# A causal attention's head loop: the next pair's transposes at other steps, the scores for the maximum later

### What is the reference?

```python
q = _l2norm(q) * scale * qn_g
k = _l2norm(k) * scale * kn_g
scores = jnp.einsum('bhqd,bhkd->bhqk', q, k) * dh ** (-0.5)
scores = jnp.where(causal, scores, jnp.finfo(scores.dtype).min)
attn = jax.nn.softmax(scores, axis=-1)
o = jnp.einsum('bhqk,bhkd->bhqd', attn, v)
```

### What does the change do?

`SIDES_AT` tells at which step of the loop which groups of transposes are issued, `PIECES_AT` the same of the pieces of plain scores, `PEAK_AT` after which step's pieces the maximum of the row is taken, and `ROWS_AT` at which step the three row products and ScalarE's copies of them stand. Before, the six groups went in twos at steps 0, 2 and 4; now one each at 0, 1, 2, 4, 5 and 7. The pieces stood at steps 2 to 11 and now stand at 6 to 16, for odd and even heads alike. The row's maximum goes from step 11 to 16 and the row products from 18 to 19. The steps of the inversions (`DIVIDE_AT`) stay.

```diff
-SIDES_AT = {0: (0, 1), 2: (2, 3), 4: (4, 5)}
-PIECES_AT = {2: (0, 1), 4: (2, 3), 5: (4, 5), 6: (6, 7), 7: (8, 9), 8: (10, 11), 9: (12, 13), 10: (14, 15), 11: (16, 17)}
+SIDES_AT = {0: (0,), 1: (1,), 2: (2,), 4: (3,), 5: (4,), 7: (5,)}
+PIECES_AT = {6: (0,), 8: (1, 2), 9: (3, 4), 10: (5, 6), 11: (7, 8), 12: (9, 10), 13: (11, 12), 14: (13, 14), 15: (15, 16), 16: (17,)}
 SETS = 3
-PEAK_AT = 11
-ROWS_AT = 18
+PEAK_AT = 16
+ROWS_AT = 19
 TAKE_AT = (5, 13, 1)
 DIVIDE_AT = (7, 15, 3)
```

### What did one profiled run look like?

How to read it: one execution, slowest core, us unless ns; L and a number is a source line. 1 busy time by engine, 2 the same in 40 slices (tenths; PEclk the granted TensorE clock), 3 DMA queues, 4 the chain that set the end, 5 groups by cost and what they waited for, 6 DMA issues and landing times. The chain is left out here.

```text
span 2051.3 us, 22307 instructions
## 1 busy us (share of the span) xinstructions
PE 1730.4 (84%) x6956; PEld 1233.0 (60%) x6956; DVE 837.3 (41%) x1594; ACT 564.6 (28%) x1118; POOL 371.3 (18%) x430
## 2 busy tenths in 40 slices
PE   4777499889989896988999778999748998679997
PEld 2333244547567464766776547889634755368896
DVE  6888532242111136154555213443511225543333
ACT  5521111011101102345555413334212022134431
POOL 6999000200000001331122101111000000021110
PEclk9999699999999998988998988999869999879998
DMA  2122201000000002000000121110040000110001
GB/s 57 20 45 46 75 1 41 16 26 0 21 22 2 4 1 92 21 0 1 1 1 1 53 59 42 41 41 0 21 140 5 26 1 0 42 42 33 29 20 50
DMA packets 71781, 58.47 MB, mean 29 GB/s; under 512 B 41977, under 2 KB 54139, under 8 KB 71693
## 3 DMA queue, kind: packets, MB, share of 16 engines
q1 hardware_dynamic: 71693, 57.32, 9.6%
HBM read 39.69 MB, written 5.12 MB: 22 GB/s over the span
## 5 line engine op out<-in xcount | busy, mean ns | idle before, releaser
L1677 PE MATMUL ps<-mix_y,mix_split 128*128 128x416 f32 (+1 forms) x1152 | 225.3, 356 | 15.6 <-POOL mix_split L1713 15.6
L1677 PEld LDWEIGHTS ps<-mix_y,mix_split 128*128 128x128 f32 x1152 | 219.4, 191 | 20.7 <-issue 16.6
L1677 PE MATMUL ps<-mix_split,mix_hid 128*125 128x512 f32 x960 | 225.4, 394 | 0.0
L1677 PEld LDWEIGHTS ps<-mix_split,mix_hid 128*125 128x125 f32 x960 | 177.9, 185 | 43.6
L235 POOL TENSOR_SCALAR local_hot<-iota,lcol 125x125 bf16<-125x125 int16 x280 | 184.1, 677 | 17.6 <-POOLq L123 17.6
L247 DVE TENSOR_SCALAR code_hot<-iota,gcol 125x500 bf16<-125x500 int16 x450 | 151.3, 405 | 36.1 <-PE ps L274 30.0
L1780 DVE SCALAR_TENSOR_TENSOR x<-ps,mix_coef,x 125x512 f32<-125x512 f32 x160 | 120.0, 750 | 88.7 <-PE ps L1677 88.7
L1775 DVE TENSOR_TENSOR mix_hid<-mix_gelu,mix_hid 128x416 fp32r<-128x416 f32 (+1 forms) x96 | 57.0, 593 | 194.7 <-ACT mix_hid L1764 194.7
L1713 POOL TENSOR_TENSOR mix_split<-mix_raw,mix_split 128x1024 fp32r<-128x1024 f32 x32 | 76.0, 2398 | 331.7 <-ACT mix_split L1753 331.7
L1395 PE MATMUL ps<-attention_probs,attention_v 125*128 125x250 f32 (+3 forms) x352 | 133.0, 461 | 0.5
L1761 ACT ACTIVATE mix_gelu<-ps,mix_b 128x416 f32<-128x416 f32 (+1 forms) x96 | 58.5, 609 | 261.0 <-PE ps L1677 261.0
(11 more groups left out here) (356 smaller groups left out, 2564.1 us busy)
## 6 DMA issues: line engine op xcount, KB each, us to landing
mix_raw<-in_L_ffn_W SPq DMA_DIRECT2D x16, 512.0 KB, 4.8
mix_raw<-in_L_ffn_w SPq DMA_DIRECT2D x16, 512.0 KB, 4.6
adj<-counts SPq DMA_DIRECT2D x25, 244.1 KB
layer_rev<-layer_scratch SPq DMA_DIRECT2D x20, 218.8 KB
graph_w<-in_L_gnn_Ws_neigh SPq DMA_DIRECT2D x3, 1024.0 KB, 5.4
graph_w<-in_L_gnn_Ws_self SPq DMA_DIRECT2D x3, 1024.0 KB, 6.6
x<-in_x SPq DMA_DIRECT2D x1, 2240.0 KB
kept_x<-x SPq DMA_DIRECT2D x1, 2240.0 KB
```

The lines of the kernel that those rows point to most:

```text
L1677: ins = nc.tensor.matmul(ps, l, r, start=(k == 0), stop=(k == len(pairs) - 1))
```

### How fast was the old version?

| | |
|---|---|
| median of 3 runs | 2050.18 us (2046.77 to 2053.41) |
| the profiled execution's own time | 2053.02 us |
| its span | 2051.3 us |
| TensorE busy | 1730.4 us, 84% |
| VectorE, ScalarE, GpSimd busy | 41%, 28%, 18% |
| 932 to 961 us, most of head 0 (head 1 is prepared) | TensorE 28.80 of 29.00 us, VectorE 10.56, granted clock 0.95 |
| 961 to 990 us, most of head 1 (head 2 is prepared, with transposes) | TensorE 24.06 of 29.00 us, VectorE 19.93, granted clock 0.88 |

### What was expected?

The prediction took TensorE to set the pace in the head loop, without slack behind new waits. Some 11 us gained against 22 us of new waits adds 11 us: 2061 us, within 2045 to 2073.

### What happened to the run time?

Change in run time: +1.1%.

| | before | after |
|---|---|---|
| median | 2050.18 us | 2073.72 us (2064.9 to 2074.68) |
| ratio | 1 | 1.0108 (95% interval 1.0081 to 1.0135) |
| the profiled execution's own time | 2053.02 us | 2071.11 us |
| loop of the heads (first to last weighing product) | 932.3 to 1160.6, 228.3 us | 926.2 to 1176.2, 250.0 us |

The account below looks back on a forecast made before the run.

Parts of the forecast that it names:

- waits for the low parts of the transposes vanish: Head loop, three odd heads: nearly all of TensorE's 8.4 us of waiting for VectorE's low parts was expected to go.
- waits for a bank held by a maximum halve: Head loop, three odd heads: about half of TensorE's 4.7 us of waiting for a bank was expected to go.
- diagonal too late, seven heads, with the reciprocal of step 15 in three: Before the row products: TensorE waits about 1 us in seven heads; the reciprocal adds about 10 us over three odd heads.
- copies of the row no longer covered: After the row products: copies take 1.5 us, one step of 0.75 us does not cover them, another 0.75 us a head.
- lower clock: TensorE after waits: the lower clock falls away in some places and comes in others; left at zero.
- The late chain: Steps 15 to 19: reductions, row's maximum and GpSimd's diagonal take about 4 us, against about 3.0 us of TensorE's work.
- The strongest case for the other side: Steps 12 to 16 stretch until diagonal and row are ready; 13.1 us of waits vanish, 2036 us; faster by over 0.3%: 0.15.

### Why the prediction had the side right and the size half

The forecast was 11 us slower; measured were 1.0108 times the time before, some 22 us, of which the loop of the heads shows 21.7 (228.3 to 250.0 us). The median, 2073.72 us, lies 0.7 us above the upper end of the forecast's range, 2073; 1.0108 times 2050.18 us, about 2072, lies just inside. That it came so near is owed to the width of the range: the sum itself had half of the change.

The main cause: two reciprocals of VectorE, 3.27 us each, stand in heads 1, 3 and 5, the odd heads that prepare a next one, in front of maxima of scores that TensorE waits for. With both put behind the row's maximum, and nothing else of the schedule changed but GpSimd's order of division and diagonal, the loop fell from 250.0 to 215.9 us and the kernel took 0.9966 times the time before. Of the 34.1 us of loop between the two, 16.9 us are waiting and 17.2 us are products that take longer at the lower clock. Without the two in the way the moved steps gain: the loop is 12.4 us shorter than in the trace of the kernel before.

Term by term, in the loop (us; the measured change is that of the two traces):

| step of the forecast | forecast | measured |
|---|---|---|
| waits for the low parts of the transposes vanish | -8.4 | -8.2 |
| waits for a bank held by a maximum halve | about -2.4 | +4.9 |
| diagonal too late, seven heads, with the reciprocal of step 15 in three | +17 | +17.5 |
| copies of the row no longer covered | +5 | +1.7 |
| lower clock | 0 | +6.0 |
| sum | +11 | +21.7 (rounding, and short gaps that no wait names) |

- **The late chain was right, almost to the microsecond.** Maximum, diagonal and row products moved to steps 16 to 19 made TensorE wait 1.14 to 1.18 us in even heads and 4.29 to 4.30 us in the three odd ones; the difference, 3.1 us, is the reciprocal of 3.27 us in between. With that reciprocal alone moved behind the maximum the odd heads waited 1.17 us too, and the loop became 15.2 us shorter.
- **The step that failed first: that half of the waits for a bank would go.** They doubled, from 1.58 to 3.21 us an odd head. The forecast did not look at the reciprocal that stays at step 7: the pieces of steps 8 and 9 still stand right behind it, and the same change puts the last group of transposes at step 7 too. VectorE took its instructions in the order of the program; the low parts of that group waited 1.90 us for ScalarE, and the reciprocal behind them began at 967.59 us and held up the maxima of steps 8 and 9. With the transposes back in twos and the pieces late as in the change, the wait was 1.02 us and the loop 16.8 us shorter. With this reciprocal too behind the maximum, the waits for a bank went to nothing.
- **The step that failed second: the clock was left at zero.** The same products took 218.62 us instead of 212.57, at a granted clock of 0.90 instead of 0.94. Behind the waits of 3.21 and 4.30 us in head 1 the clock was 0.50 for 5.7 us and 0.53 for 9.3 us. With 16 products that nothing reads in the waits of 4.30 us it stayed at 1.00 behind them, and the even heads that follow an odd one took 26.7 instead of 30.0 us (28.0 in the last pair). On the Trainium skill's page "TensorE: Matmul & The Clock Gate", section "Part 1: The HAM clock gate", the gate has two rates, half when idle and full when busy; the trace agrees, with 0.50 behind a wait and 1.00 where the wait was filled.
- **The copies of the row were put too high.** One step does not cover them, as forecast, but in even heads that cost 0.75 to 0.79 us against the 0.20 that the product waited before, and in odd heads nothing, since slow products hid it. Where the clock stayed up they showed in all seven heads, 5.3 us.
- **The forecast priced the two parts of the change as if neither touched the other; they interact.** Spread alone: loop 218.3 us, 10.0 less than before. Later pieces alone: 233.2 us, 4.9 more. Both: 250.0 us, 21.7 more. As a sum of the two it would have been 5.1 us faster.
- **The strongest case for the other side** was that late pieces stretch the last steps enough for the diagonal to be ready, at 2036 us. The diagonal was late in all seven heads. A time like it came another way, with both reciprocals out of the way: 2037.87 us, beside 2044.3 us of the kernel before.

Left open: why the clock falls after waits of about 1.2 and 0.8 us in some places and not in others. In the changed kernel it fell behind those of head 4 (0.58 over 4.0 us), and not behind those of heads 0, 2 and 6; with the waits of 4.30 us filled, it fell in the last head, which then took 25.4 instead of 22.2 us.

### What carries over to other kernels?

When work moves to later steps, look on the engine that consumes it for long instructions that stay at their step: a reciprocal of 3.27 us in a queue that is worked off in order delays what stands behind it by its whole length, and by more when the instruction ahead of it waits. Price a new wait of TensorE at its own length plus the stretch at half clock behind it; here the two were about equal. Measure the parts of such a change one by one: the spread, which shortened the loop by 10.0 us by itself, lengthened it by 16.8 us beside the later pieces.

### What did the runs show of the hardware that was not expected?

- Two schedules with nearly the same idle time ran at different clocks. With the transposes spread and nothing else changed, TensorE stood still for 14.7 us of the loop in waits of at most 2.2 us, and the mean clock was 1.00. Before it was 15.7 us, with waits of 2.08 and 0.95 us within six microseconds of each other among them, and the clock was 0.94; there the waits of 2.08 us were followed by products at 0.50 in all three odd heads. Each is one traced execution, and no run shows what decided it: the longest wait alone does not, as it was no shorter where the clock stayed up.
- A reciprocal of 128x500 in float32 takes VectorE 3.27 us, while the maximum along 125x512 takes 0.69 us: per element of a row 6.5 against 1.3 ns. The Trainium skill's page "VectorE: DVE Perf Modes", section "First, the fixed hardware budget", says that the reciprocal is an iterative divide; that it takes nearly five times as long per element fits this, but no run here shows how it is made.
